# Gated delta-rule layer on 8 cores: heads in pairs through one ring of eight PSUM banks, without constant matmuls, all steps in a new order

## The diff under test

- The state part works on pairs of heads, in five kinds of step that take their banks from the ring: E0 (both heads' e0), ES (state of the pair as one product of 256 columns, and the first chunk's outputs), KS (products of state with keys and queries, each head on its own 64 rows and with a bank of its own), E1, AO. The evictions E0r, ESr, E1r (ScalarE), KSr, AOr (VectorE) cover both heads or both products at once. The slots SE and SO go.
- The ring has 8 banks. The first turn of the feed-forward weights (WT) goes through it too.
- The steps KW are gone.
- Some scratch tiles share memory. The lanes' scratch `laneT` now lies in `laneX`, so that the wait for the turned lanes of the batch before stands ahead of LANEP.0 rather than behind LANEP.7; ZBg of later batches waits for the last `gm` of the batch before.
- `ORDER`, the list of all steps, is laid out anew from end to end.

```diff
-WARMERS = 3
 ORDER = """
...
-TAKES = {"FU": 2, "MX": 2, "GR": 2}
-NRING = 6
+        "WT", "E0", "ES", "KS", "E1", "AO")
+TAKES = {"FU": 2, "MX": 2, "GR": 2, "WT": 3, "KS": 2}
+NRING = 8
...
-        laneT = sb("laneT", [P, 256])
         laneX = sb("laneX", [P, BLK, BLK])
+        laneT = laneX[:, 0:8, :].rearrange("p j i -> p (j i)")
...
-        eps0 = sb("eps0", [P, 5, P])
-        eps1 = sb("eps1", [P, 2, P])
-        Sb = sb("Sb", [P, 2, P])
-        qse = sb("qse", [P, 4, P])
+        eps0 = sb("eps0", [P, 2, 2, P])
+        eps1 = sb("eps1", [P, 2, 2, P])
+        Sb = sb("Sb", [P, 2, 2, P])
...
-        BE = ctx.enter_context(nc.psum_tensor("bank_e", [P, 512], F32))
-        BO = ctx.enter_context(nc.psum_tensor("bank_o", [P, 512], F32))
...
+        def pair(t, p):
+            return V2[:, par(), t, 2 * p:2 * p + 2, :]
+        def with_slot(h, slot):
+            v = par() * NT * NH + NH + h
+            return VQ[:, v:slot + 1:slot - v, :]
...
                     if a == 0:
                         pool.wait_ge(s_lin, cnt(i, 1, 1) * 16)
+                        if not zero(i):
+                            pool.wait_ge(s_tout, i * 16)
...
                     if a == PIECES - 1:
                         pool.sem_inc(s_solved, 1)
-                        if not zero(i):
-                            pool.wait_ge(s_tout, i * 16)
-                            hold(pool)
...
-                if kind == "SE":
...
-                        if h is not None:
-                            ins = nc.scalar.activation(eps0[:, h % 5, :], BE[:, 0:P], ACT.Copy)
...
-                            ins = nc.scalar.activation(Sb[krows(h), h % 2, :], BE[krows(h), P:2 * P], ACT.Copy)
...
-                            ins = nc.scalar.activation(eps1[:, h % 2, :], BE[:, 2 * P:3 * P], ACT.Copy)
...
-                            ins = nc.scalar.activation(values(0, h), BE[:, 3 * P:4 * P], ACT.Copy, scale=-1.0)
+                if kind in ("E0", "E1"):
...
+                    nc.scalar.activation(eps[:, a % 2, :, :].rearrange("p n d -> p (n d)"), b[:, 0:2 * P], ACT.Copy)\
+                      .then_inc(read(kind, a), 1)
+                if kind == "ES":
...
+                    nc.scalar.activation(Sb[:, a % 2, :, :].rearrange("p n d -> p (n d)"), b[:, 0:2 * P], ACT.Copy)\
+                      .then_inc(s_st, 1)
+                    nc.scalar.activation(pair(0, a).rearrange("p n d -> p (n d)"), b[:, 2 * P:4 * P], ACT.Copy, scale=-1.0)\
+                      .then_inc(read("ES", a), 1)
...
-                if kind == "SO":
...
-                            nc.vector.scalar_tensor_tensor(v1, BO[:, 0:P], eG3[:, batch[0] % 3, u:u + 1], v1, ALU.mult, ALU.subtract)\
-                              .then_inc(s_r1, 1)
-                            ins = nc.vector.tensor_scalar(qse[:, h % 4, :], BO[:, P:2 * P], eG3[:, batch[0] % 3, u:u + 1], None,
-                                                          ALU.mult)
...
-                            ins = nc.vector.tensor_tensor(values(1, h), qse[:, h % 4, :], BO[:, 3 * P:4 * P], ALU.add)
+                if kind == "KSr":
...
+                    for n in range(2):
+                        h = 2 * a + n
+                        dve.wait_ge(*filled(i, "KS", a, n))
+                        nc.vector.scalar_tensor_tensor(
+                            with_slot(h, QSE + h % 4), bank("KS", a, n)[:, 0:2 * P].rearrange("p (w d) -> p w d", w=2),
+                            eG3[:, batch[0] % 3, NH + h:NH + h + 1], with_slot(h, NIL), ALU.mult, ALU.subtract)\
+                            .then_inc(read("KS", a, n), 1)
+                if kind == "AOr":
...
+                    nc.vector.tensor_tensor(pair(1, a), VQ[:, q:q + 2, :],
+                                            bank("AO", a)[:, 0:2 * P].rearrange("p (n d) -> p n d", n=2), ALU.add)\
+                        .then_inc(read("AO", a), 1)
...
-                            ins = mm(BE[:, P:2 * P], Kt[:, h - h % 2:h - h % 2 + 2, :].rearrange("p h d -> p (h d)"),
-                                     eps0[:, h % 5, :], start=True, stop=True)
...
-                            for w in range(2):
-                                ins = mm(BO[:, w * P:(w + 1) * P], KQ[:, h // 2, w, P:2 * P], Sb[:, h % 2, :],
-                                         start=True, stop=True)
...
-                if kind == "KW":
...
-                    for n in range(WARMERS):
-                        mm(R[b][:, :], identb[:, :], bc(negm[:, :], 1, 4), start=True, stop=True)
+                if kind == "E0":
+                    b = take("E0", a)
...
+                    for n in range(2):
+                        h = 2 * a + n
+                        ins = mm(b[:, n * P:(n + 1) * P], tri(NT * h), values(0, h), start=True, stop=True)
+                    ins.then_inc(full("E0", a), 1)
+                if kind == "ES":
+                    b = take("ES", a)
...
+                    mm(b[:, 0:2 * P], Kt[:, 2 * a:2 * a + 2, :].rearrange("p h d -> p (h d)"),
+                       eps0[:, a % 2, :, :].rearrange("p n d -> p (n d)"), start=True, stop=True)
+                    for n in range(2):
+                        ins = mm(b[:, (n + 2) * P:(n + 3) * P], att(NT * (2 * a + n)), eps0[:, a % 2, n, :],
+                                 start=True, stop=True)
+                    ins.then_inc(full("ES", a), 1)
+                if kind == "KS":
+                    banks = [take("KS", a, n) for n in range(2)]
+                    pe.wait_ge(s_st, cnt(i, NP, a + 1))
+                    KQ = kq()
+                    for w in range(2):
+                        for n in range(2):
+                            ins = mm(banks[n][:, w * P:(w + 1) * P], KQ[krows(n), a, w, P:2 * P], Sb[krows(n), a % 2, n, :],
+                                     start=True, stop=True)
+                            if w == 1:
+                                ins.then_inc(full("KS", a, n), 1)
+                if kind == "E1":
+                    b = take("E1", a)
...
+                        ins = mm(b[:, n * P:(n + 1) * P], tri(NT * h + 1), values(1, h), start=True, stop=True)
+                    ins.then_inc(full("E1", a), 1)
+                if kind == "AO":
+                    b = take("AO", a)
...
+                        ins = mm(b[:, n * P:(n + 1) * P], att(NT * (2 * a + n) + 1), eps1[:, a % 2, n, :],
+                                 start=True, stop=True)
+                    ins.then_inc(full("AO", a), 1)
```

More of the change, by code:

```diff
@@ new lines @@
+    QKr.5.1 DD.2.1 VPs.1.0 DDr.2.1 LANEP.1.0 QKt.1.1 QKs.1.1 VPs.2.0 LANEP.2.0 GCr.0.1 DDr.1.1 QKs.2.1 VP.5.0 VPt.4.0
+    VPs.3.0 QT.2.1 VT.0.0 LANEP.3.0 VPr.5.0 QKt.4.1 QKt.3.1 QKs.3.1 VPs.4.0 QKt.5.1 QKs.4.1 LANEP.4.0 VPt.5.0 QT.1.1
+    QTr.1.1 KT.0.0 VT.2.0 VT.3.0 VTr.0.0 LANEP.5.0 QN.1.1 FW.1.0 LANEP.6.0 QKs.5.1 KT.1.0 LANEP.7.0 VTr.2.0 KTr.1.0
+    VPs.5.0 VP.0.1 VTr.3.0 VT.1.0 QTr.2.1 QT.5.1 TSTORE.0.0 VTr.1.0 DDg.3.1 QT.3.1 QN.2.1 VT.5.0 QT.4.1 QTr.4.1 QTr.3.1
+    FW.2.0 KTr.0.0 STORE.0.0 VT.4.0 VTr.4.0 VTr.5.0 QN.3.1 SSr.0.1 GR.0.1 VP.1.1 QTr.5.1 WT.0.0 WTr.0.0 DD.3.1 CJ.0.1
@@ new lines @@
+    AOr.3.0 LANEP.3.1 SQ.2.0 GP.2.0 ES.5.0 ESr.5.0 GP.1.0 OS.0.0 LANEP.4.1 KS.4.0 KS.5.0 VPt.5.1 VTr.3.1 KSr.4.0 KT.1.1
+    HT.1.0 GP.5.0 SQ.3.0 KSr.5.0 HTr.1.0 GPr.2.0 E1.4.0 KTr.1.1 XQ0.1.1 E1.5.0 GP.0.0 GPr.1.0 E1r.5.0 OS.1.0 AO.5.0
+    XQ.0.1 GP.4.0 E1r.4.0 LN.0.3 AOr.5.0 AO.4.0 GP.3.0 XQr.0.1 LANEP.5.1 VPs.5.1 GPr.0.0 XN.0.2 OG.1.0 AOr.4.0 OG.0.0
+    XNr.0.2 GPr.3.0 FU.0.1 OG.2.0 ZB.0.2 QK.0.2 ZBr.0.2 FUr.0.1 SQ.4.0 OT.1.0 QKr.0.2 OG.3.0 QK.1.2 SQ.5.0 OT.0.0
+    OTr.0.0 QKr.1.2 QKt.0.2 GPr.4.0 YO.0.0 VP.0.2 OS.2.0 OTr.1.0 QKs.0.2 GPr.5.0 QKt.1.2 OT.2.0 VPr.0.2 WO.0.0 QK.3.2
@@ new lines @@
+    FUm.0.1 FU.1.1 QKs.1.2 OTr.2.0 FUr.1.1 VT.2.1 ZBe.0.2 WO.1.0 OG.5.0 VTr.2.1 VT.5.1 OG.4.0 VPt.0.2 QK.2.2 WO.2.0
+    LANEP.6.1 ZBg.0.2 QKr.2.2 LANEP.7.1 OT.3.0 QK.4.2 VP.1.2 FUm.1.1 TSTORE.0.1 OTr.3.0 VTr.5.1 STORE.0.1 OT.4.0
+    TFETCH.0.1 QKr.3.2 GC.0.2 GCr.0.2 QK.5.2 QKt.2.2 QKr.4.2 QKt.3.2 QT.0.2 OTr.4.0 WO.3.0 QTr.0.2 DDg.0.2 QKr.5.2
+    VP.2.2 DD.0.2 OT.5.0 WO.4.0 VPr.1.2 QN.0.2 DDr.0.2 OTr.5.0 QKt.4.2 DDg.1.2 QKs.2.2 FETCH.0.1 QT.1.2 WO.5.0 VP.3.2
+    VPt.1.2 QKs.3.2 DD.1.2 VPr.2.2 MY.0.1 MY.1.1 VPs.0.2 MYr.0.1 VPr.3.2 YOr.0.0 MZ.0.1 QKs.4.2 MYr.1.1 MZr.0.1 MY.2.1
@@ new lines @@
+    QTr.1.2 MZ.1.1 MY2.0.1 QKt.5.2 QT.2.2 MYr.2.1 XR.0.1 MZr.1.1 VPt.3.2 QN.1.2 DDg.2.2 QT.3.2 DD.2.2 MY2r.0.1 SSr.0.2
+    QTr.2.2 MX.1.1 DDg.3.2 MZ.2.1 QKs.5.2 VPt.2.2 DDr.2.2 VT.4.1 MZ2r.0.1 E0.0.1 QTr.3.2 DD.3.2 QT.5.2 MZr.2.1 GR.1.2
+    DDr.1.2 E0r.0.1 GR.0.2 HQ.0.1 CJ.0.2 VTr.4.1 MY2r.1.1 QN.2.2 QN.3.2 QT.4.2 GRr.3.2 ES.0.1 DDg.4.2 GRr.1.2 DD.4.2
+    QTr.4.2 GRr.0.2 SSr.1.2 GRr.2.2 ESr.0.1 QTr.5.2 E0.1.1 E0r.1.1 KS.0.1 QN.4.2 QN.5.2 DDg.5.2 DDr.4.2 CJ.1.2 GR.3.2
+    KSr.0.1 DDr.3.2 SSr.2.2 GR.2.2 GRr.4.2 GRr.5.2 GR.4.2 MX.2.1 E1.0.1 DD.5.2 E1r.0.1 CJ.2.2 DDr.5.2 GRr.6.2 ES.1.1
@@ new lines @@
```

(125 more changed lines are left out.)

266 lines of the change are left out of this document (79 added, 187 removed).

## The computation

```python
# x: (32, 256, 128); NH, DK, DV = 12, 64, 128; xn = layernorm(x)
q = silu(causal_conv4(xn @ Wq)); k = silu(causal_conv4(xn @ Wk)); v = silu(causal_conv4(xn @ Wv))
gk = -exp(A_log) * softplus(xn @ Wgk + dt_bias);  beta = sigmoid(xn @ Wb + b_b)
q = l2norm(q) * DK ** -0.5;  k = l2norm(k)           # per head
def step(S, inp):                                    # over the 256 tokens, S is DK x DV per head
    S = S * exp(gt)
    delta = (vt - kt @ S) * bt
    S = S + outer(kt, delta)
    return S, qt @ S
o = o * rsqrt(mean(o * o) + 1e-5) * g_norm_weight * g * sigmoid(g)    # g = xn @ Wg
attn = o.reshape(b, l, 1536) @ Wo
h = silu(fp4(xn) @ fp4(w_gate).T) * (fp4(xn) @ fp4(w_up).T)           # 352 wide, blocks of 16
return x + attn + fp4(h) @ fp4(w_down).T
```

## The kernel as it stood

| | |
|---|---|
| median of 3 runs | 424.8 us (424.43 to 427.39) |
| profiled execution | 428.78 us, span of the slowest core 427.1 us |
| spans of the eight cores | 412.0 to 427.1 us |
| granted TensorE clock, median of each die | 0.935 and 0.949 |
| busy, share of span | PE 84%, PEld 65%, DVE 76%, ACT 69%, POOL 53% |
| chain that ended last, by engine | PE 28%, POOL 27%, DVE 24%, DMA 8%, issue 6%, SPq 5%, ACT 2% |

### Profiler output for the unedited kernel

The page is one execution under the profiler, slowest core; times in us unless marked ns, Lnnn a source line. Parts: engine busy times, 40 slices in busy tenths (PEclk is TensorE's granted clock), DMA queues, the critical chain, the costliest instruction groups (busy, mean ns, idle before and its releaser), DMA issues.

```text
span 427.1 us, 9592 instructions; the slowest of 8 cores (412.0 to 427.1 us)
## 1 busy us (share of the span) xinstructions
PE 360.7 (84%) x3287; PEld 278.8 (65%) x3287; DVE 323.6 (76%) x892; ACT 295.9 (69%) x885; POOL 226.2 (53%) x338
## 2 busy tenths in 40 slices
PE   3976775575888998899989997988999986999997
PEld 0744454243557985687766876665789855789977
DVE  5689999998799865796999799999885342813353
ACT  1688657482737787668898889885685971556784
POOL 2126648987360688840454389997348882100021
PEclk9999997886999998999999999899999996579999
DMA  6710030002404000050000300004410016000000
GB/s 149 190 39 2 0 74 2 0 0 69 76 1 86 3 2 2 17 114 24 5 2 2 76 1 2 0 1 95 78 50 2 1 39 117 3 2 2 2 26 14
DMA packets 46065, 14.62 MB, mean 34 GB/s; under 512 B 39008, under 2 KB 44448, under 8 KB 46016
## 3 DMA queue, kind: packets, MB, share of 16 engines
q1 hardware_dynamic: 45296, 13.96, 14.9%
q10 hardware_dynamic: 720, 0.03, 0.1%
HBM read 9.14 MB, written 4.85 MB: 33 GB/s over the span
## 4 chain that ended last, share of the span: by engine, by line
PE 28%; POOL 27%; DVE 24%; DMA 8%; issue 6%; SPq 5%; ACT 2%; DVEq 0%; POOLq 0%; ACTq 0%
POOL laneA L626 10%; POOL laneT L623 10%; DVE vc L912 5%; DVE KQ L912 5%; PE ring L1409 4%; DVE UP L1013 4%; POOL gm L601 3%; DMA laneA<-to_lanes 3%; DMA to_lanes<-UP 2%; DMA xin<-_attn_hidden_states_dram 2%; PE ring L1391 2%; PE ring L1244 2%; POOL rO L638 2%; PE bank_o L1370 2%; DVE ssr L990 1%
## 5 line engine op out<-in xcount | busy, mean ns | idle before, releaser
L601 POOL TENSOR_TENSOR gm<-gparts,mle 128x512 fp32r<-128x512 f32 x48 | 49.7, 1057 | 54.7 <-PE ring L1176 33.0
L626 POOL TENSOR_TENSOR laneA<-laneA,laneT 96x30 f32<-96x30 f32 (+14 forms) x120 | 63.7, 531 | 9.4
L623 POOL TENSOR_TENSOR laneT<-laneA 96x30 f32<-96x30 f32 (+14 forms) x120 | 60.6, 505 | 8.9
L912 DVE SCALAR_TENSOR_TENSOR vc<-ring,cvv,vc 128x255 f32<-128x255 f32 (+1 forms) x144 | 57.9, 472 | 3.0 <-ACT vc L745 2.8
L912 DVE SCALAR_TENSOR_TENSOR KQ<-ring,ckq,KQ 128x255 f32<-128x255 f32 (+1 forms) x144 | 57.9, 473 | 2.8 <-ACT KQ L722 2.4
L638 POOL TENSOR_TENSOR rO<-ov,mhalf 128x8 f32<-128x8 f32 x12 | 19.8, 1647 | 66.1 <-DVE ov L1074 65.7
L1062 DVE SCALAR_TENSOR_TENSOR V<-bank_o,eG,V 128x128 f32<-128x128 f32 x48 | 16.7, 348 | 42.7 <-PE bank_o L1375 31.0
L1013 DVE SCALAR_TENSOR_TENSOR UP<-ring,cj,decays 128x256 f32<-128x256 f32 x96 | 39.2, 476 | 2.8 <-PE ring L1207 2.5
L1086 DVE SCALAR_TENSOR_TENSOR V<-V,rO,ring 128x128 f32<-128x128 f32 x96 | 26.4, 341 | 13.5 <-POOL rO L638 13.2
L1383 PE MATMUL ring<-negm,identb 128*128 128x512 bf16 x96 | 28.5, 419 | 8.8 <-DVE KQ L912 5.8
L664 ACT ACTIVATE junk<-V 128x128 f32<-128x128 f32 x96 | 29.1, 311 | 2.1 <-DVE V L1068 0.5
(11 more groups left out here) (165 smaller groups left out, 1029.5 us busy)
## 6 DMA issues: line engine op xcount, KB each, us to landing
to_lanes<-UP SPq DMA_DIRECT2D x16, 96.0 KB, 3.1
laneA<-to_lanes SPq DMA_DIRECT2D x4, 384.0 KB, 3.5
from_lanes<-laneA SPq DMA_DIRECT2D x4, 384.0 KB, 3.0
UP<-from_lanes SPq DMA_DIRECT2D x16, 96.0 KB, 3.9
turned_lanes<-laneX SPq DMA_DIRECT2D x4, 288.0 KB
N<-turned_lanes SPq DMA_DIRECT2D x12, 96.0 KB, 3.7
wv<-in_L_attn_Wv_dram SPq DMA_DIRECT2D x1, 768.0 KB, 8.1
wo<-in_L_attn_Wo_dram SPq DMA_DIRECT2D x1, 768.0 KB, 7.4
```

What stands on the lines that cost most here:

```text
L601: ins = nc.gpsimd.tensor_tensor(out=gm[:, n, :, :, :], in0=bc(gparts[:, n, :, 2 * a:2 * a + 2].rearrange("p t h -> p h t"), 3, P), in1=mle ...
L623: link(nc.gpsimd.tensor_tensor(t, A[:, 0:m, j:j + 1].broadcast_to([LANES, m, n]), A[:, j:j + 1, j + 1:BLK].broadcast_to([LANES, m, n]), AL ...
L626: link(nc.gpsimd.tensor_tensor(w, w, t, ALU.add))
L912: ins = nc.vector.scalar_tensor_tensor(acc[:, n, s:T], src[:, n * T:n * T + T - s], wt(n)[:, TAPS - 1 - s:TAPS - s], acc[:, n, s:T], ALU.m ...
```

## Timing with the edit

Change in run time: -3.0%.

The changed kernel takes 413.5 us (median of 4 runs, 411.08 to 419.04); the ratio to the kernel before is 0.970, 95% interval 0.960 to 0.979. Its profiled execution took 414.96 us, its slowest core 413.2 us. Medians are over all executions, ratios and their intervals only over those in which neither half of the chip was slowed, so the two can differ a little.

A forecast was written before the change was run, and what follows sets the result against it. Mostly packed, not latency bound: VectorE full from 60 to 90 us, TensorE tight behind 120 us. Gains 11 (constants) + 5 (ScalarE, VectorE) + 4 (round trips, banks) - 5 (clock) = 15 us, so about 410 us, range 396 to 427.

The forecast's parts named there:

- The constant matmuls give 11 us, less 5 us for a lower clock: TensorE: removing 96 constant matmuls (28.5 us) takes 10 to 12 us off the path; longer gaps lower the clock, costing 5.
- The reads by ScalarE cost 16 us less: ScalarE's reads of state products: 96 reads of 256 columns cost about 37 us instead of 53, 16 us less.
- VectorE saves 13 us: VectorE: pair of operations becomes one of two planes, 33.1 to 22.8 us, 10 less; wide additions save some 3 more.
- The products of state with keys and queries save nothing: TensorE's products of state with keys and queries: same count, each on half the rows; nothing counted for them.
- Forms, banks and shorter chains bring 9 us: ScalarE and VectorE savings: 4 to 6 us on the path; shorter round trips and two extra banks: perhaps 4 at the end.
- If the clock falls the time ends at 435 us: TensorE: some 50 us more busy at half clock cost 25 us; with pair-chain waits, 435 us; chance of slower 0.18.
- seventeen slots: State part: round trips of six pairs replace seventeen slots; with two extra banks worth perhaps 4 us at the end.

## Review

### Why the prediction came out in its range, and which of its steps failed

The main cause of the gain is the new order of the steps, which the prediction counted as nothing. With all of the change but the order the kernel took 424.9 us, ratio 0.999 (0.995 to 1.003); with the order as well 413.5 us, ratio 0.970 (0.960 to 0.979). The forecast of 410 us was near by luck: 11 us (6 after the lower clock) were counted for the constant matmuls, which gave nothing that can be measured, and the order, counted as nothing, gave 11 us.

- The constant matmuls give 11 us, less 5 us for a lower clock: this step failed. Left out of the kernel before alone, they gave 429.4 us, ratio 1.010 (0.998 to 1.023); put back into the changed kernel, they cost about 3 us (416.2 against 413.5). Their 28.5 us were read as load on an engine that is busy 84% of the span. But 9.1 us of them stood where TensorE had time: up to 100 us VectorE is the full engine (89.1 of 100.4 us busy, TensorE 63.7). And without them the other matmuls ran at a lower granted clock: in the first stage 0.93 before, 0.85 with the old order and no constants, 0.77 in the changed kernel, all on core 4. Another 11.6 us stood between the second and the third store of GpSimd's inverses, where TensorE was busy 103.5 of 111.5 us. Without them that stretch was no shorter (114.0 against 111.4 us, medians of the cores) and TensorE's busy time in it fell by only 4.9 us. Over the whole span TensorE's busy time fell by 13.6 us in the median core, half of the 28.5; the other half went into slower matmuls. Why the removal did not shorten the stretch in which TensorE too was nearly full is not shown; VectorE was busy 102.4 of its 111.5 us, and may have held it. The Trainium skill says in "TensorE: Matmul & The Clock Gate", in its part on the HAM clock gate, that the throttled state is the default and activity releases it. The traces agree: in the changed kernel TensorE has nothing to do from 19.6 to 30.2 us, its granted clock is 1.00 (2.4 GHz) until 22 us and 0.50 (1.2 GHz) from 24 to 32 us, and it is 1.00 again from 34 to 36 us, after matmuls had filled most of the 4 us before. The kernel before had 1.00 from 10 to 60 us.
- The reads by ScalarE cost 16 us less: the total came out, 295.9 to 279.9 us busy, but in part by luck. With the old order and the same forms it was 286.6 us, 9.3 us less than before, although a read of 256 columns lasts 388 ns or less, about as forecast. ScalarE's operations too overlap where they follow each other: the old reads, 53 us by their mean durations, kept ScalarE busy for 42.9 us. The other 6.4 us are five activation-table loads of 1283 ns that the new order saves (27 instead of 32), which the prediction did not name.
- VectorE saves 13 us: mis-sized. Its busy time fell by 6.2 us, from 323.6 to 317.4. The new operation does last 476 ns, but the mean of one operation was added up where operations follow each other without a gap, and there they overlap: 18 taps of 472 ns take 7.10 us in the time line, 394 ns each. The pair that was removed takes 0.52 us from start to start and not 0.69, the new operation 0.39 to 0.40 us, so 48 of them save about 6 us and not 10.
- The products of state with keys and queries save nothing: mis-sized the other way. The 192 matmul records kept their length (278 and 289 ns), but TensorE's time in them fell from 29.8 to 15.5 us, since the two heads of a pair now use 64 rows each of the array and run side by side. "TensorE: Matmul & The Clock Gate" of the Trainium skill states in its part on packing small matmuls that products placed on different tiles of the array run concurrently; the row agrees.
- Forms, banks and shorter chains bring 9 us: with the constants gone from both, the forms and eight banks took the time from 429.4 to 424.9 us, 4.5 us, with overlapping intervals. (The prediction also named seventeen slots; the old state part has two interleaved kinds, 16 and 14.)
- If the clock falls the time ends at 435 us: the clock fell, from medians of 0.935 and 0.949 for the two dies to 0.905 and 0.896, and the end still came earlier. Much of the fall lies ahead of the first store of GpSimd's inverses (0.91 to 0.79, medians of the cores), where VectorE is the engine that is full.
- The term that was missing: the order. Against the same kernel in the old order it took 19.8 us of VectorE's idle time, on core 4, out of the stretch behind the first store of GpSimd's inverses and put 8.6 us into the stretch ahead of it. When GpSimd has inverted the blocks of the last batch, 214 of 1189 steps are left instead of 260, and the stretch from there to the end is 65.7 us long instead of 70.6 us (medians of the cores; the 75.3 us of the kernel before had already come down without the order). With the old sequence kept up to the store of batch 1 and the new one behind it, the kernel took 417.1 us, so most of the order's worth lies behind that store. The reverse took 438.3 us, more than the kernel before: the 34 steps that the new order does ahead of that store had filled a wait of TensorE for the inverses on their way through DRAM, 7.4 us in this run and 1.0 us where they were kept for it.
- The new order has a flaw at its start: VectorE waits 9.8 us for the load of batch 1's x ahead of the first taps. With that one step, batch 1's layer norm, moved behind 9.5 us of taps the kernel took 409.0 us instead of 413.5.

What stays open: how much of the 11 us that the order brings belongs to the eight banks, for which this order was laid out. The new order with six banks, or with the old forms, was not tried.

### What to carry to other kernels

When a change lays out anew the order in which engines walk through their work, cost the order first: mark an event that both versions share (here the store of GpSimd's inverses in each batch), count which steps stand ahead of it in each, and compare the idle time of the fullest engine from mark to mark. Filler work on an engine is worth what it leaves when removed alone, not its busy time; ask whether another engine is the full one where it stands. And work moved ahead helps only if it was not the cover of a later wait.

### What the runs showed of the hardware that was not expected

- Products of 64 rows on the two halves of the array, issued in turn into separate banks, take half the engine's time: 15.5 us for 192 records of 289 ns, against 29.8 us for 192 of 278 ns on 128 rows.
- VectorE reads two operand planes at unequal distances in one operation of 128x256 in 476 ns, the same as a plain one of that size. The two of 128x128 that it replaces last 348 and 341 ns. From start to start, back to back, it is 0.39 to 0.40 us against 0.52 us for the two.
- In the kernel before without its constants, cores 0 and 1 were granted a mean clock near 0.867 and the other six 0.911 to 0.931, in the same program. Between the second and the third store of GpSimd's inverses cores 0 and 1 stood at about 0.81 while cores 2 and 3, on the same die, had 0.98 and 1.00. On core 1 matmuls were busy 108.65 us there, 5 us more than on the slowest core before with the constants still among them.
- A change of order alone changed how many activation tables ScalarE loads: 27 loads of 1283 ns instead of 32.
